# Attention batches laid out anew: work moved between engines, shifts folded into biases, value products by eight heads

**Profile.** One profiled execution on the slowest core, in us unless ns is written; L12 is line 12 of the kernel. 1 busy time (PEld: TensorE's weight loads), 2 busy tenths in 40 slices (PEclk: granted clock), 3 DMA queues, 4 the chain that ended last, 5 costly groups with the idle time before them and its releaser, 6 DMA issues.

```text
span 596.1 us, 19111 instructions
## 1 busy us (share of the span) xinstructions
PE 535.0 (90%) x6243; PEld 464.2 (78%) x6243; DVE 469.2 (79%) x1671; ACT 278.6 (47%) x570; POOL 346.5 (58%) x336
## 2 busy tenths in 40 slices
PE   3869887998998898998988988898999999999998
PEld 3856775776776776776766776577999999999998
DVE  6757978889989899899899899966556765766564
ACT  2315645555556546555556556554332243234240
POOL 2557878789788788788788798891121112112100
PEclk9856999999999999999999999899999999999999
DMA  8677567586686685685685774500000000100011
GB/s 294 174 146 115 128 104 131 116 126 141 122 124 133 123 134 124 123 136 126 120 133 127 123 139 113 87 20 1 19 18 33 20 18 18 35 18 18 18 35 36
DMA packets 39538, 56.13 MB, mean 94 GB/s; under 512 B 5272, under 2 KB 32344, under 8 KB 39512
## 3 DMA queue, kind: packets, MB, share of 16 engines
q1 hardware_dynamic: 38672, 54.84, 46.8%
q10 hardware_dynamic: 840, 0.95, 0.5%
HBM read 34.76 MB, written 20.99 MB: 94 GB/s over the span
## 4 chain that ended last, share of the span: by engine, by line
PE 46%; DMA 16%; DVE 15%; SPq 14%; issue 8%; DVEq 1%; ACT 0%; POOL 0%; POOLq 0%
DMA stack<-qk_parts 10%; DVE shifted L631 7%; SPq L224 7%; DMA qk_parts<-qk 5%; PE attn_ps L800 5%; PE attn_ps L799 5%; PE attn_ps L801 5%; SPq L244 4%; PE scores_ps L849 4%; PE scores_ps L799 3%; SPq L237 3%; PE scores_ps L801 3%; PE scores_ps L800 3%; PE attn_ps L879 3%; PE trans_ps L799 3%
## 5 line engine op out<-in xcount | busy, mean ns | idle before, releaser
L308 POOL TENSOR_TENSOR shifted<-shifted,row_max 128x512 f32<-128x512 f32 x256 | 271.2, 1084 | 66.0 <-DVE row_max L631 65.2
L631 DVE CUSTOM_DVE_ANT_0 shifted<-scores_ps,bias 128x256 f32<-128x256 f32 x512 | 185.4, 416 | 31.1 <-PE scores_ps L849 30.5
L407 ACT ACTIVATE probs_t<-trans_ps 128x512 f32<-128x512 f32 x256 | 139.0, 596 | 131.3 <-PE trans_ps L865 128.7
L849 PE MATMUL scores_ps<-stack 49*128 49x256 f32 x512 | 67.2, 340 | 28.1 <-DVE row_max L631 17.1
L865 PE MATMUL trans_ps<-ident,shifted 64*128 64x64 f32 x2048 | 88.8, 227 | 0.7 <-issue 0.4
L297 POOL TENSOR_TENSOR ln_rs<-ln_ve,minus_half 128x2 f32<-128x2 f32 x32 | 22.7, 708 | 112.2 <-DVE ln_ve L521 112.1
L384 ACT ACTIVATE hT<-job_y,mod 128x256 f32<-128x256 f32 x64 | 32.6, 560 | 117.2 <-PE job_y L808 110.3
L865 PEld LDWEIGHTS trans_ps<-ident,shifted 64*128 64x128 f32 x2048 | 81.4, 143 | 3.6 <-issue 1.7
L849 PEld LDWEIGHTS scores_ps<-stack 49*128 49x128 f32 x512 | 41.0, 193 | 49.1 <-issue 43.2
L879 PE MATMUL attn_ps<-probs_t,v_ones 128*32 128x256 f32 x1024 | 71.1, 397 | 1.2 <-ACT probs_t L407 1.2
L799 PE MATMUL attn_ps<-w_hi,gelu_hi 128*128 128x256 f32 x240 | 68.6, 286 | 0.0
(11 more groups left out here) (137 smaller groups left out, 1233.8 us busy)
## 6 DMA issues: line engine op xcount, KB each, us to landing
stack<-qk_parts SPq DMA_DIRECT2D x192, 128.0 KB
qk_parts<-qk SPq DMA_DIRECT2D x128, 128.0 KB
tokens<-in_x_dram SPq DMA_DIRECT2D x16, 256.0 KB, 5.0
out_dram<-result SPq DMA_DIRECT2D x15, 256.0 KB, 2.1
probs_t<-in_L_cond_Wmlp_dram SPq DMA_DIRECT2D x1, 1024.0 KB, 8.6
result<-in_L_cond_Wmlp_dram SPq DMA_DIRECT2D x4, 256.0 KB, 5.0
stack<-pad_scores SPq DMA_DIRECT2D x64, 4.0 KB
shifted<-in_L_cond_Wqkv_dram SPq DMA_DIRECT2D x1, 768.0 KB, 6.4
```

The lines of the kernel that those rows point to most:

```text
L308: pool.tensor_tensor(s, s, row_max[:, u, :].unsqueeze(2).to_broadcast([P, 2, S]), ALU.subtract).then_inc(shift_done, 1)
L407: act.activation(pair[:, :, 64 * half:64 * half + 64], trans_ps[half][:].rearrange("p j (t r) -> p (j t) r", r=64), ACT.Exp).then_inc(exp_ ...
L631: dve.tensor_tensor_reduce(out=shifted[:, u % 8, qt], in0=scores_ps[SCORE_BANKS[u]][:, qt], in1=bias[:, qt], scale=1.0, scalar=-FLT_MAX, o ...
L849: last = pe.matmul(scores_ps[SCORE_BANKS[2 * p + half]][:, qt], stack[rows, p // 4, 0, p % 4, qt * P:(qt + 1) * P], stack[rows, p // 4, 1, ...
```

**Old kernel.**

| | us |
|---|---|
| Median of three runs (593.05 to 596.32) | 595.91 |
| Profiled execution, own time | 597.88 |
| Span of its trace | 596.1 |
| Busy: TensorE, VectorE, GpSimd, ScalarE | 535.0, 469.2, 346.5, 278.6 |
| TensorE busy from 0 to 38 us | 21.50 of 38 |
| TensorE busy from 400 to 596 us (MLP) | 191.50 of 196 |
| Waits of TensorE's scores for the stack, 200 to 292 us | 1.1, 3 times |
| Waits of VectorE for scores, 200 to 292 us | 4.9, 7 times |

**Task.**

```python
def _adaln(x, c, Wss, bss):
    ...
    h = (x - mu) * jax.lax.rsqrt(var + LN_EPS)
    ss = _linear(jax.nn.silu(c), Wss, bss)
    s, sh = jnp.split(ss, 2, axis=-1)
    return (1.0 + s)[:, None, :] * h + sh[:, None, :]
...
h = _adaln(x, t_vec, Wss1, bss1)
qkv = _linear(h, Wqkv, bqkv).reshape(B, L, 3, nh, hd)
...
scores = jnp.einsum('bhqd,bhkd->bhqk', q, k) / jnp.sqrt(jnp.asarray(hd, x.dtype))
scores = scores + attn_mask + attn_bias
...
w = jax.nn.softmax(scores, axis=-1)
attn_out = jnp.einsum('bhqk,bhkd->bhqd', w, v)
...
x = x + _linear(attn_out, Wproj, bproj)
h2 = _adaln(x, t_vec, Wss2, bss2)
m = _linear(jax.nn.gelu(_linear(h2, Wmlp1, bmlp1), approximate=False), Wmlp2, bmlp2)
return x + m
```

**Patch.**

- VectorE no longer normalizes x, rounds h, or evacuates and installs v: ScalarE does these. ScalarE takes the layer norm as a scale and a bias, for which VectorE makes a small shift column.
- The shift of the modulation is no longer added to h. Its products with the weights are made once, before the batches, and come with b_qkv as a bias of q, k and the attention output (`qkv_bias`).
- The bias of the projection is no longer added to x by GpSimd; one matmul of a row of ones adds it in PSUM for each half.
- The value products take eight heads at a time, out of twice as many buffers for the probabilities. They run in steps 0 and 4 of the next batch.
- In every step the transposes of the pair three back stand ahead of the scores on TensorE. q's products move to step 7 of two batches before, the projection to step 2 of two batches after, and the other parts to the steps shown.

The diff, cut to its core (`qk_tiles` and `products` keep their form; the prologue is left out):

```diff
-            def add_b_proj(b):
-                pool.wait_ge(xhat_ready, 2 * b + 2)
-                xb = tokens[:, bass.ds(b, 1)].rearrange("p o t c -> p (o t) c")
-                pool.tensor_tensor(xb, xb, b_proj_row[:].unsqueeze(1).to_broadcast([P, TT, H]),
-                                   ALU.add).then_inc(x_biased, 1)
...
+            def normalize_x(i, b):
+
+                act.wait_ge(ln_shift, i + 1)
+                wait(act, x_transposed, i)
+                act.nop(nofuse=True)
+                xb = tokens[:, bass.ds(b, 1)].rearrange("p o t c -> p (o t) c")
+                for t in range(TT):
+                    act.activation(xhat[:, t], xb[:, t], ACT.Identity, scale=ln_rs[:, t:t + 1],
+                                   bias=ln_nm[:, t:t + 1]).then_inc(xhat_ready, 1)
...
+            def scale_high(b):
+
+                act.wait_ge(x_transposed, b + 1)
+                wait(act, h_split, b)
+                wait(act, v_products, b)
...
+                    act.activation(hT_hi[:, t], job_y[:, t], ACT.Identity,
+                                   scale=mod[:, t, bass.ds(b, 1)]).then_inc(h_rounded, 1)
+
+            def evacuate_v(b, ps, spare):
+                act.wait_ge(v_products, b + 1)
+                wait(act, v_installed, b - 1)
+                act.activation(v_next[spare][:], ps[:], ACT.Copy).then_inc(v_evacuated, 1)
+
+            def install_v(b, spare):
+
+                act.wait_ge(v_evacuated, b + 1)
+                wait(act, attended, 2 * b)
+                act.activation(v_ones[:, :, :, 0:D], v_next[spare][:].rearrange("p t (h d) -> p t h d", d=D),
+                               ACT.Copy).then_inc(v_installed, 1)
...
             def round_attn(b):
                 act.wait_ge(n_transposed, b + 1)
                 wait(act, proj_products, b)
-                act.activation(attnT_hi[:], job_x[:], ACT.Copy).then_inc(n_rounded, 1)
+                act.nop(nofuse=True)
+                for t in range(CT):
+                    act.activation(attnT_hi[:, t], job_x[:, t], ACT.Identity,
+                                   bias=qkv_bias[:, 4 + t, bass.ds(b, 1)]).then_inc(n_rounded, 1)
...
+            def shift_of(i):
+
+                dve.wait_ge(ln_rstd, i + 1)
+                wait(dve, xhat_ready, 2 * i)
+                dve.scalar_tensor_tensor(ln_nm[:], ln_mv[:, :, 0], -1.0, ln_rs[:], ALU.mult, ALU.mult).then_inc(ln_shift, 1)
...
+            def split_scaled(b):
+
+                dve.wait_ge(h_rounded, 2 * b + 2)
+                dve.nop(nofuse=True)
+                for t in range(CT):
+                    last = dve.scalar_tensor_tensor(hT_lo[:, t], job_y[:, t], mod[:, t, bass.ds(b, 1)],
+                                                    hT_hi[:, t].bitcast(F32), ALU.mult, ALU.subtract)
+                last.then_inc(h_split, 1)
 
...
-            def evacuate_v(b):
-                dve.wait_ge(v_products, b + 1)
-                wait(dve, v_installed, b)
-                dve.tensor_tensor(v_next[:], job_x[:], b_v_row[:].unsqueeze(1).to_broadcast([P, TT, H]),
-                                  ALU.add).then_inc(v_evacuated, 1)
-
-            def install_v(b):
-
-                dve.wait_ge(v_evacuated, b + 1)
-                wait(dve, attended, GROUPS * b)
-                dve.tensor_copy(v_ones[:, :, :, 0:D], v_next[:].rearrange("p t (h d) -> p t h d", d=D)).then_inc(v_installed, 1)
...
             def split_attn(b):
-                dve.wait_ge(n_rounded, b + 1)
-                dve.tensor_tensor(attnT_lo[:], job_x[:], attnT_hi[:].bitcast(F32), ALU.subtract).then_inc(n_split, 1)
+                dve.wait_ge(n_rounded, 2 * b + 2)
+                dve.nop(nofuse=True)
+                for t in range(CT):
+                    last = dve.scalar_tensor_tensor(attnT_lo[:, t], job_x[:, t], qkv_bias[:, 4 + t, bass.ds(b, 1)],
+                                                    attnT_hi[:, t].bitcast(F32), ALU.add, ALU.subtract)
+                last.then_inc(n_split, 1)
 
             def first_residual(b):
                 dve.wait_ge(proj_products, b + 1)
-                dve.wait_ge(x_biased, b + 1)
                 xb = tokens[:, bass.ds(b, 1)].rearrange("p o t c -> p (o t) c")
-                dve.tensor_tensor(xb, job_y[:], xb, ALU.add).then_inc(x1_ready, 1)
...
+            def batch(b, prev=True, prev2=True, nxt=True, nxt2=True, nxt3=True, chunk=None, chunk_next=None):
                 for s in range(PAIRS):
-                    if cur:
-                        bias_and_max(b, 2 * s)
-                        bias_and_max(b, 2 * s + 1)
-                    if s == 0 and not qk:
+                    bias_and_max(b, 2 * s)
+                    bias_and_max(b, 2 * s + 1)
+                    if s == 0 and nxt:
                         split_q(b + 1)
-                    if s == 0 and nxt2 and qk:
-                        dve.wait_ge(x_loaded, 16 * (b + 3))
-                        ln_moments_of(b + 2, b + 2)
+                    if s == 0 and nxt2:
+                        shift_of(b + 2)
                     if s == 0 and chunk is not None:
-                        dve.wait_ge(x1_ready, chunk + 1)
-                        ln_moments_of(B + chunk, chunk)
-                    if s == 1 and nxt and qk:
-                        split_q(b + 1)
-                    if s == 2 and nxt and qk:
+                        shift_of(B + chunk)
+                    if s == 1 and prev2:
+                        split_attn(b - 2)
+                    if s == 2 and nxt:
                         split_k(b + 1)
-                    if s == 2 and nxt2 and qk:
-                        ln_normalize(b + 2, b + 2)
-                    if s == 2 and chunk is not None:
-                        ln_normalize(B + chunk, chunk)
-                    if s == 3 and cur and qk:
-                        install_v(b)
-                    if s == 3 and nxt:
-                        evacuate_v(b + 1)
-                    if s == 4 and prev:
+                    if s == 3 and prev2:
+                        first_residual(b - 2)
+                    if s == 4 and nxt3:
+                        dve.wait_ge(x_loaded, 16 * (b + 4))
+                        ln_moments_of(b + 3, b + 3)
+                    if s == 4 and chunk_next is not None:
+                        dve.wait_ge(x1_ready, chunk_next + 1)
+                        ln_moments_of(B + chunk_next, chunk_next)
+                    if s == 6 and nxt2:
+                        split_scaled(b + 2)
+                    if s == 6 and chunk == 0:
+                        dve.wait_ge(v_products, B)
+                        round_h(0)
+                        split_modulated(0)
+                    if s == 7 and prev:
                         normalize(b - 1, 0)
                         normalize(b - 1, 1)
-                    if s == 5 and nxt2:
-                        dve.wait_ge(v_products, b + 2)
-                        round_h(b + 2)
-                    if s == 5 and chunk == 0:
-                        dve.wait_ge(v_products, B)
-                        round_h(B)
-                    if s == 2 and not cur:
-                        ln_moments_of(B + 2, 2)
-                        ln_normalize(B + 2, 2)
-                    if s == 5 and not cur:
-                        split_h2(1)
-                    if s == 6 and prev:
-                        split_attn(b - 1)
-                    if s == 6 and not cur:
-                        for j in range(4):
-                            split_gelu(0, j, gelu_hi, gelu_lo)
-                    if s == 7 and nxt2:
-                        split_h(b + 2, rounded=True)
-                    if s == 7 and chunk == 0:
-                        split_h(B, rounded=True)
-                    if s == 7 and prev:
-                        first_residual(b - 1)
-
-            batch(0, prev=False, qk=False)
-            batch(1)
-            with dve.Fori(2, B - 2) as b:
+
...
             def q_tiles(b):
                 pe.wait_ge(h_split, b + 1)
-                wait(pe, v_evacuated, b)
-                qk_tiles(b, 0, job_x, q_products)
+                qk_tiles(b, 0, job_y, q_products)
 
             def k_tiles(b):
-                pe.wait_ge(h_modulated, 2 * b + 2)
+                pe.wait_ge(q_split, 2 * b + 2)
                 qk_tiles(b, 1, job_y, k_products)
 
-            def v_tiles(b):
-                pe.wait_ge(q_split, 2 * b + 2)
+            def v_tiles(b, ps):
+                if ps is job_y:
+                    pe.wait_ge(k_split, 2 * b + 2)
                 for t in range(TT):
                     rows = slice(t * P, (t + 1) * P)
-                    last = products(job_x[:, t], [(hT_hi[:, c, rows], hT_lo[:, c, rows], wqkv_hi[:, c, 2 * H:3 * H],
-                                                   wqkv_lo[:, c, 2 * H:3 * H]) for c in range(CT)])
+                    last = products(ps[:, t], [(hT_hi[:, c, rows], hT_lo[:, c, rows], wqkv_hi[:, c, 2 * H:3 * H],
```

(223 more changed lines are left out.)

231 lines of the change are left out of this document (133 added, 98 removed).

**Effect.** Slower: a run takes 1.6% more time than it did.

The changed kernel took 604.48 us (median of four runs, 604.03 to 604.96), the kernel before 595.02 us beside it. The ratio is 1.0162, with a 95% interval of 1.0129 to 1.0195: slower by about 9.5 us. The profiled execution after took 604.42 us, with a span of 602.6 us; that of before was 597.88 us, so the two traces are 6.5 us apart and the medians 9.5, because the profiled execution of the kernel before lies 2.9 us above its median.

The account below looks back on a forecast made before the run. The batch period was taken as bound by DMA latency plus the first three steps, not by VectorE or TensorE alone. 596 - 9 (batches) - 1 (prologue) + 1 (batch 0) + 2 (tail) = 589; predicted 588 us, range 575 to 599.

Parts of the forecast that it names:

- The prologue loses about 1 us by an earlier h.: Start before the batches: h is ready earlier, so the prologue gets about 1 us shorter.
- A period of about 22.1 us: Attention batches: k's split 8.5 us into its batch, period down from 22.76 us, 0.65 us over some 14 batches, 9 us.
- VectorE's relief: Attention batches: VectorE loses 3.6 us of work a batch and gains some, about 3.2 us less.
- only the first three steps count in the loop: Attention loop: period is DMA latency plus three steps; moments (about 1.4 us) leave them, a split (about 0.9 us) enters.
- Batch 0 and the tail: Batch 0 makes k's products of batch 1, 1 us more; the tail takes value products and a projection, about 2 us.
- The MLP stage: Behind the attention batches: it keeps its matmuls, so its length was left unchanged.
- The strongest way to the other side: Transposes and step 0 value products delay scores, k's split stays 9.1 us, batch 0 and tail add 4; slower chance 0.15.

**Why the prediction was wrong.**

The main cause of the slower time is the start. The first scores came at 42.40 us in place of 32.68, 9.72 us later, and the time rose by 9.5 us (ratio 1.0162, interval 1.0129 to 1.0195). The prediction added 9 us of gain in the batches, 1 us of gain in the prologue, 1 us of loss in batch 0 and 2 us in the tail, 589 us in sum (it then named 588).

- **"The prologue loses about 1 us by an earlier h."** This step failed: it expected the prologue 1 us shorter, and the prologue grew by 9.72 us. To fold the shift of the modulation into biases, its products with the weights of q and k were put ahead of the first products of q: 32 matmul records, 6.99 us, on the path. The prediction looked at which stage the operations lie in, not at what stands in front of the first products, and gave these products no price. Put alone into the kernel before, they moved its first scores by 3.84 us and its time by 0.63% (interval 0.31 to 0.96), 3.7 us; the trace of that run does not show the delay carried through, as its first two batches took it back and batches 2 to 13 lost 2.4 us again. Cut to a quarter in the changed kernel, they gave back 4.32 us of the start and 3.6 us of the median.
- **ScalarE's new duties were counted as free.** It has the idle time in the mean, but it works its list in order. In the prologue it normalized x of batch 1, which waits for VectorE, and rounded the MLP weights (1.90 us) before it rounded q of batch 0. With q and k rounded first, and all else as changed, the first scores came 4.29 us earlier and the time fell from 604.48 to 601.08 us. x of batch 0, normalized behind ScalarE's own DMA issues, came at 7.06 in place of 5.83 us.
- **With the shift products cut and q and k rounded first** the kernel took 598.33 us, ratio 1.0059 (1.0032 to 1.0085), with the first scores at 35.47 us. So two thirds of the loss of 9.5 us are shown to be these two. In the traces 3.79 us of the gain stand at the start of batch 14, and 1.7 us come in batch 15, in which the granted clock did not fall.
- **"A period of about 22.1 us", 9 us over the batches.** The mechanism held for the change as it is, the size was off. A batch lasts as long as the split of k, VectorE's low half, comes into it plus the way of its parts through DRAM and back. That way took 13.65 us before, 13.63 after, and 13.59 with the scores ahead of the transposes. The split was expected at 8.5 us and came at 8.88 (before 9.11). The prediction counted VectorE's operations that leave and enter the first three steps, but up to the third pair's scores the path ran along TensorE, before and after, and there the value products of eight heads, 1.86 us in one piece, now stand in step 0; moved behind the third pair's scores, they let the split come at 8.16 us. The mean period fell by 0.41 us, from 22.87 to 22.46, and the batches from 0 to 13 gave back 6.14 us in this pair of traces.
- **VectorE's relief was rightly held to be worth little.** It was 2.4 us a batch (3.2 expected), and its waits for scores grew from 4.9 to 16.5 us in four batches.
- **That only the first three steps count in the loop** was too simple. With the eight heads' products moved behind the third pair's scores, k's split came at 8.16 us, but the period was 22.60 and the time 609.46 us: the chain then ran along the engines' own steps and held no DMA. A split of k at 8.5 us need not have given 22.1.
- **Batch 0 and the tail, 1 and 2 us of loss.** Batch 0 lasted 23.74 in place of 22.25 us, 1.5 more. From the start of batch 14's scores to the first MLP result the changed kernel lost 5.3 us (2.31 + 2.99) where 2 were expected. In batch 15, value products took 3.59 us at a granted clock of 0.66 from 380 to 385 us; from 376 to 379 us TensorE had been busy for 1.16 us (the same products took 1.93 at 392.33 us, at 1.00). In the three variants with a shorter start this fall is missing, and batch 15 takes 18.0 in place of 19.65 us up to its last scores. Behind the last scores, TensorE waits 2.27 us for the low half of the second MLP input (before 0.81). No run took the tail apart.
- **The MLP stage was left at its length.** From its first result to the end it took 2.4 us less, 169.6 in place of 171.98 us, and so in every trace of the changed kernel and its variants; the reason is open.
- **The strongest way to the other side** that was named (600 us) was right in part. It had k's split late by the value products in step 0, which the run that moved them bears out, and 4 us in batch 0 and the tail, where 6.8 came. It also blamed the order of transposes and scores: putting the scores first again, as in the kernel before, made the changed kernel slower, 621.29 us. It did not name the start either.

**What to carry to other kernels.**

When work is folded into a bias or moved to another engine for a loop's sake, look at the first iteration: what has to be ready before the first product, and what else stands in that engine's list ahead of it. Twelve batches that gain 0.4 us each, about 5 us, do not pay for a start that is 10 us longer. Relieving the busiest engine of a loop brings only what the next limit leaves; here a round trip through DRAM stood at 22.5 us and the engines' steps at about the same.

**What the runs showed of the hardware that was not expected.**

- The same kind of matmul record (128 x 16, float32) took 6.99 us for 32 at 13.47 us, 0.22 each, and about 0.11 each at 29 us (16 records from 28.94 to 30.73 us), though the granted clock is shown as 1.00 in both stretches. It is the stretch and not the kind of matmul: products of 128 x 256 took 0.21 us each from 20.65 to 24.9 us and 0.12 from 25.9 us on, both shown at 1.00, and 0.21 again at 46 us, where the granted clock is shown as 0.50. The trace does not say why the first 25 us run at that pace.
- An order inside a step decided whether a wait for DMA was filled. With transposes to do meanwhile, the granted clock was 1.00 from 200 to 292 us; without them, a wait of 2.02 us was followed by 0.63, and the period grew from 22.5 to 24.2 us (23.8 on average; 22.6 and 22.8 in the two batches whose clock did not fall).
